# A bias row copied into PSUM by ScalarE instead of a bias product on TensorE

## What was changed

For the third layer the bias product goes. `b3` is loaded twice side by side into a new tile on all 128 partitions, and ScalarE copies this tile into bank 2 in a stage of its own (`lay_bias`, lag 8, between `normalise` and the gelu of layer 1), as soon as VectorE's residual of the tile before has read the bank. TensorE's products then wait for the copy and are added to it. One bias product before the loop starts the bank, and ScalarE waits for it and for the two loads before its first stage.

```diff
+        bias_row = ring("bias_row", [P, 2 * D])
...
+        laid_done, opened = sem("laid_done"), sem("opened")
+        row_got = sem("row_got")
...
                 for l, b in enumerate((b1, b2, b3)):
                     sp.dma_start(bias[:, l, :], ...).then_inc(b_got, 16)
+                for s in range(2):
+                    sp.dma_start(bias_row[:, s * D:(s + 1) * D],
+                                 b3.rearrange("(o n) -> o n", o=1).to_broadcast([P, D])).then_inc(row_got, 16)
...
                 pe.wait_ge(s_bias, 2)
+                t_.matmul(pM[2][:, :], two_ones[:, :], bias_mix[:, 2, :], start=True, stop=True).then_inc(opened, 1)
...
                         pe.wait_ge(xl_done[l], v.n + 1)
-                        at_least(pe, h_done[l] if l < 2 else x2_done, v.n)
-                        t_.matmul(pM[l][:, :], two_ones[:, :], bias_mix[:, l, :], start=True, stop=False, skip_group_check=True)
+                        if l < 2:
+                            at_least(pe, h_done[l], v.n)
+                            t_.matmul(pM[l][:, :], two_ones[:, :], bias_mix[:, l, :], start=True, stop=False,
+                                      skip_group_check=True)
+                        else:
+                            pe.wait_ge(laid_done, v.n + 1)
...
                 nc.scalar.preload_act_table(ACT.Gelu_apprx_tanh)
+                act.wait_ge(row_got, 32)
+                act.wait_ge(opened, 1)
...
+                def lay_bias(v):
+
+                    at_least(act, x2_done, v.n)
+                    nc.scalar.activation(pM[2][:, :], bias_row[:, :], ACT.Copy).then_inc(laid_done, 1)
+
...
-                stages = [(high(0), 3), (high(1), 5), (high(2), 7), (normalise, 2), (gelu(0), 4), (finish, 12), (gelu(1), 6)]
+                stages = [(high(0), 3), (high(1), 5), (high(2), 7), (normalise, 2), (lay_bias, 8), (gelu(0), 4), (finish, 12), (gelu(1), 6)]
```

## The computation

```python
# x: (50000, 256) f32; src, dst: 25000 edges; three 256x256 layers with biases
def gcn_layer(x, W, b):                  # self loops included in src, dst, norm
    h = x @ W
    return segment_sum(h[src] * norm[:, None], dst, num_segments=50000) + b

x = x + gcn(layernorm(x))                # gcn: layer 1, gelu, layer 2, gelu, layer 3
xn = layernorm(x)
weights = xn @ wr + br                   # the 24999 best rows go through the FFN
y = gelu(xn[sel] @ w1 + fb1) @ w2 + fb2
x = x + (xn, with y * weight added on the selected rows)
```

## The kernel as it stood

| what | value |
| --- | --- |
| the profiled execution | 3972.23 us, span 3970.4 us, mean granted clock 0.941 |
| TensorE, VectorE, ScalarE, GpSimd busy over the span | 87%, 72%, 57%, 65% |
| L597, bias product 128x512, x588 | median 398 ns, 59.1 to 1348.5 us |
| L637, ScalarE copy of 128x512 out of PSUM, x588 | 310.6 us, mean 599 ns |
| L753, VectorE residual add, 400 to 900 us, x76 | 49.9 us, mean 656 ns |
| 100 to 360 us: VectorE (L788) waited for GpSimd's powers (L537) | 20.7 us, 29 times |
| 400 to 900 us: TensorE (L597) waited for VectorE's residual (L753) | 10.3 us, 4 times |
| 1030 to 1340 us: VectorE (L753) waited for TensorE (L396) | 22.8 us, 45 times |
| 1030 to 1340 us: ScalarE (L637) waited for TensorE (L589) | 71.6 us, 50 times |
| ScalarE busy, 600 to 800 us; 1100 to 1300 us | 140.75 us; 148.93 us |

### Its profile

How to read it: one execution, slowest core, us unless ns; L and a number is a source line. 1 busy time by engine, 2 the same in 40 slices (tenths; PEclk the granted TensorE clock), 3 DMA queues, 4 the chain that set the end, 5 groups by cost and what they waited for, 6 DMA issues and landing times. The chain is left out here.

```text
span 3970.4 us, 90526 instructions
## 1 busy us (share of the span) xinstructions
PE 3468.2 (87%) x24452; PEld 3188.3 (80%) x24452; DVE 2850.4 (72%) x8852; ACT 2252.2 (57%) x4527; POOL 2570.4 (65%) x2712
## 2 busy tenths in 40 slices
PE   4999999999999699989989883004999999999998
PEld 3999999999999688889977773004999999999997
DVE  3888999999988688878879997672445444444454
ACT  2777677676777577755547664002555555555554
POOL 4886577777888787756656555775555555555555
PEclk7999999999999899999999997556999999999999
DMA  5998788888666499978879886552111111111110
GB/s 99 206 214 237 263 275 288 270 286 273 229 208 212 134 277 267 267 237 264 270 217 272 251 254 208 172 175 71 45 43 45 48 45 43 44 48 47 41 31 17
DMA packets 525275, 684.11 MB, mean 172 GB/s; under 512 B 100771, under 2 KB 355898, under 8 KB 524766
## 3 DMA queue, kind: packets, MB, share of 16 engines
q1 hardware_dynamic: 427058, 506.24, 41.3%
q0 software_dynamic: 93456, 173.60, 15.5%
q10 hardware_dynamic: 4400, 0.05, 0.1%
HBM read 328.59 MB, written 363.29 MB: 174 GB/s over the span
## 5 line engine op out<-in xcount | busy, mean ns | idle before, releaser
L1799 DVE TENSOR_TENSOR hid_lo<-hid,hid_hi 128x512 fp32r<-128x512 f32 x416 | 287.9, 692 | 585.3 <-ACT hid_hi L1760 585.3
L396 PE MATMUL bank<-w_hi,xt_lo 128*128 128x256 f32 x2352 | 663.8, 282 | 0.0
L395 PE MATMUL bank<-w_lo,xt_hi 128*128 128x256 f32 x2352 | 662.7, 282 | 0.0
L394 PE MATMUL bank<-w_hi,xt_hi 128*128 128x256 f32 x2352 | 662.4, 282 | 0.0
L1756 ACT ACTIVATE hid<-bank,fb_col 128x512 f32<-128x512 f32 x416 | 287.0, 690 | 552.8 <-PE bank L1697 552.8
L1015 POOL DMA_INDIRECT msg<-rows,got_src x392 | 376.0, 959 | 191.3 <-PE bank L1063 118.9
L637 ACT ACTIVATE xt_hi<-bank 128x512 fp32r<-128x512 f32 x588 | 310.6, 599 | 297.1 <-PE bank L589 295.7
L1711 PE MATMUL bank<-f_hi,hid_hi 128*128 128x256 f32 x1664 | 473.2, 284 | 0.0
L1714 PE MATMUL bank<-f_lo,hid_hi 128*128 128x256 f32 x1664 | 470.9, 283 | 0.0
L1713 PE MATMUL bank<-f_hi,hid_lo 128*128 128x256 f32 x1664 | 470.6, 283 | 0.0
L395 PEld LDWEIGHTS bank<-w_lo,xt_hi 128*128 128x128 f32 x2352 | 446.3, 190 | 26.5
(11 more groups left out here) (290 smaller groups left out, 10635.4 us busy)
## 6 DMA issues: line engine op xcount, KB each, us to landing
rows<-hid SPq DMA_DIRECT2D x392, 256.0 KB
rows<-n SPq DMA_DIRECT2D x196, 256.0 KB
rows<-eo SPq DMA_DIRECT2D x392, 128.0 KB
own<-rows SPq DMA_DIRECT2D x392, 128.0 KB
xin<-in_x_dram SPq DMA_DIRECT2D x195, 256.0 KB, 3.2
out_dram<-xin SPq DMA_DIRECT2D x195, 256.0 KB, 4.2
x_dst<-xd SPq DMA_DIRECT2D x98, 256.0 KB
own<-x_dst SPq DMA_DIRECT2D x196, 128.0 KB
```

The costliest lines, as they stand in the source:

```text
L394: nc.tensor.matmul(out_ps, hi(k), whi(k), start=False, stop=False, skip_group_check=True)
L395: nc.tensor.matmul(out_ps, hi(k), wlo(k), start=False, stop=False, skip_group_check=True)
L396: last = nc.tensor.matmul(out_ps, lo(k), whi(k), start=False, stop=(k == KC - 1), skip_group_check=True)
L1799: v_.tensor_tensor(hid_lo[:, f % 4, :], hid[:, f % 2, :], hid_hi[:, f % 4, :].bitcast(F32), ALU.subtract).then_inc(hl_done, 1)
```

## Expected

GpSimd was taken to bound the outer stretches and VectorE the middle; gains of about 0, 0 and 0 to 5 us, less 1 to 3 us at start-up, gave about 3970, predicted as 3969 us, range 3954 to 3982.

## Measured

Change in run time: -0.53%.

The changed kernel took 3949.38 us (5 runs, 3944.37 to 3952.45) against 3971.71 us (5 runs) before: ratio 0.9947, 95% interval [0.9936, 0.9958], 0.5% or 22 us faster. The prediction (3969 us, no change) missed it, and its range ended at 3954 us. The profiled span is 3950.7 us, 19.7 us shorter.

The account below looks back on a forecast made before the run.

Parts of the forecast that it names:

- the start-up: Before the node pass's steps: two broadcast loads get ahead of those VectorE waits for; 1 to 3 us lost.
- GpSimd as the pace of the last 49 steps: Four table gathers a step: GpSimd nearly full, TensorE can run ahead only some 4 us; gain 0 to 5 us.
- 98% in all: Last 49 steps: GpSimd's 81% busy time plus 54.6 us of issue in 310 us, taken as nearly full.
- GpSimd as the pace of the whole first stretch: First 49 steps, four scatters each: GpSimd's 82% busy plus issue fill about one step; gain about 0.
- VectorE as the pace of all 98 middle steps: Steps with gathered rows' statistics: VectorE 93% busy, TensorE already waiting for its residual; gain 0.
- room for the 0.6 us: Node pass: ScalarE, 70 to 75% busy, can take the copy's 0.6 us more a step.
- the feared slowing: Middle 98 steps: ScalarE's residual wait delays gelus; if transposes are reached, 0.2 us a step, 3990 us; slower: 0.14.
- The ceiling of 61 us: All 196 node-pass steps: if TensorE alone set them, 0.31 us each would go, to about 3910 us.

## Looking back

### Why the prediction was wrong

**The main cause of the gain** is the time of TensorE that the third layer's bias product took, in the steps that TensorE paces. In the timeline the gap from layer 2's last product to layer 3's first fell from 0.36 to 0.12 us. VectorE's residual starts once a step; in four stretches, 100 of the 196 steps, TensorE had set its pace before, and there 5.7 + 4.5 + 5.7 + 6.6 = 22.5 us were saved. In three of them (residuals 47 to 74, 133 to 158, 160 to 190) the step fell from about 6.26 to 6.05 us. In the first (28 to 46) it fell to GpSimd's 6.12 us, and four short steps then caught up with TensorE, whose own step was 6.05 us. The node pass's last residual came 22.7 us earlier. That the two sums agree so well is in part luck: where the form of VectorE's code changes, 3.8 us more were gained at one place and 1.0 and 2.3 us lost at two others, and the start-up lost 0.9 us. With the product put back and all else of the change kept, the kernel took 3979.8 us, beside 3979.82 us for the kernel before. The Trainium skill ("TensorE: Matmul & The Clock Gate", section "Back-to-back issue gap") gives a product of 512 columns at 2.4 GHz, taken alone, about 216 ns start to start; the trace, at a granted clock of 1.00, has 0.23 to 0.24 us to the next product, slightly more.

**The step that failed: GpSimd as the pace of the last 49 steps.** The prediction took GpSimd's 81% busy and its issue time as "98% in all", so that TensorE could run ahead by only some 4 us, and priced the stretch at 0 to 5 us. The steps fell to 6.05 us and stayed there, and saved about 11 us (from residual 138 on). Two things were wrong. Even 98% of 6.27 us is 6.15 us, which leaves 0.12 us a step, 6 us in 49 steps. And the 98% was no measure of what was left: after the change GpSimd stood at 98% again (80% busy, 18% issue), of a step 0.2 us shorter. Part of it may not have been work. GpSimd's power instruction (L537, after L543), which is released by VectorE's sums, took 1210 ns before and 1054 ns after, in these groups from 1200 to 1300 us of the kernel before

```profile
L537 POOL TENSOR_TENSOR rs_all<-veps,minus_half 128x4 f32<-128x4 f32 x16 | 19.4, 1210 | 1.2
```

and of the kernel after:

```profile
L543 POOL TENSOR_TENSOR rs_all<-veps,minus_half 128x4 f32<-128x4 f32 x17 | 17.9, 1054 | 0.4
```

Without these 0.16 us GpSimd's own step would be about 6.15 - 0.16 = 5.99 us, an estimate from the two groups, under the new 6.05 us. What the instruction did in the longer time no row says; before, it started 0.09 us behind the end of the sum that it reads, and after, 0.34 us behind it (at 1195.7 and 1201.6 us), so a wait counted as busy is a likely reading, and not shown. That GpSimd doesn't pace the step is measured: it kept up at 6.05 us. The trace before had the sign of it: VectorE had no wait for the powers between 1030 and 1340 us, and its residual did wait for TensorE 45 times (22.8 us).

**The second failed step: GpSimd as the pace of the whole first stretch.** "Gain about 0" held for 28 residuals (6.12 us before and after). But GpSimd's 6.12 us is less than TensorE's 6.26 us: TensorE had begun with some lead, lost it, and from residual 28 it set the pace. The 20.7 us that VectorE waited for powers lay almost all in the first part, between 100 and 260 us of the kernel before:

```profile
DVE shift_all L788 <- POOL rs_all L537: 19.7, 26, 1.5
```

One total for the stretch hid the change of pace. Residuals 28 to 46 were 5.7 us shorter after.

**The third: VectorE as the pace of all 98 middle steps.** The prediction took its proof, the product that starts 0.14 us after the residual ends, from 703 us alone. The first 28 of VectorE's steps with the gathered rows' statistics are straight-line code and ran in about 6.27 us, TensorE's pace; they fell to 6.05 us (4.5 us), and so did the last of them, straight-line too (residuals 133 to 145, 2.5 us). For the 56 steps between them, a loop in VectorE's code, the prediction was right: 6.54 us before and after. With these 56 written out, the changed kernel took 3938.13 us, the one before 3970.23 us: the change was worth 32 us. In the stretch itself (residuals 76 to 133) it was worth 13.2 us, and 0.2 us with the loop. So the form of VectorE's code, not its work, withheld about a third of what the change can give.

**What was right.** ScalarE had room for the 0.6 us; TensorE's wait of about 0.3 us for the copy in the loop stayed inside the step, and the feared slowing through ScalarE's later gelus did not come: the loop's steps were 6.54 us with and without the copy. The kernel with neither product nor copy, which leaves b3 out of the node pass, took 3944.75 us beside 3950.12 us for the changed one, with overlapping intervals, and its node pass ended 3.2 us earlier; a price of the copy of a few us is neither shown nor excluded. The start-up lost 0.9 us (1 to 3 us forecast). The ceiling of 61 us was taken at 0.31 us a product, measured in the loop where TensorE was waiting; where TensorE paces the product is worth 0.21 to 0.24 us, or 196 x 0.22 = 43 us.

### What to carry to other kernels

Ask for the pace of a pipeline step by step, not by stretch: list the starts of one instruction that occurs once a step, and look at who waits for whom at each level of the step. A busy share near 100% is no limit by itself; an instruction may read longer while its engine has slack, as GpSimd's power seems to have done, so an engine counts as the pace only where others wait for it. An engine's step can also differ with the form of its code: before a load is moved off one engine, see whether another is held back in a loop by the form of its code.

### What the runs showed that was not expected

- VectorE's stages with the gathered rows' statistics take 6.54 us a step in a loop with register addresses and computed waits, and at most 6.05 us, TensorE's pace, as straight-line code. Its short instructions start 0.12 to 0.16 us apart in the one, 0.07 to 0.08 us in the other; the statistics and aggregates don't differ. Which part of the form costs the time is open.
- Where the code of an engine passes from one form to the other, a single step is long, and not by the same amount in each kernel. From residual 75 to 76 it was 12.6 us before, 12.4 with the product put back and 12.5 in the kernel before written out; 9.0, 9.9 and 9.7 in the changed kernel, its repeat and its written-out form; 10.9 and 11.2 with neither product nor copy. So it too is shorter without the product. What decides it stays open.
- The change rests on TensorE's products adding to what ScalarE wrote into the bank. The Trainium skill ("PSUM — Partial Sum Buffer", section "The four PSUM rules") says that a write by ScalarE leaves TensorE's written marks alone and that a product adds only where a mark is set; the changed kernel's one opening product ahead of the loop fits that. No run here shows the bank without it.
